# Resolving duplicate edges in a matmul's exponents, and re-planning which weight parts are split, in a one-core graph layer pair

### What is the reference?

```python
# layer 0, graph: 16 heads; seven 1024x1024 weights (q, k, v, iq, ik, iv, o)
mask = full((N, N), -inf).at[src, dst].set(softplus(etw)[edge_type - 1])   # last duplicate wins
mask[i, i] = softplus(etw)[3] where it is still -inf
scores = einsum('hnd,hmd->hnm', q2, k2) * scale + mask
x = x + softmax(scores) @ v2 @ wo.T + bo
# layer 0, feed-forward: 1024 -> 4096, 12 butterfly steps, gelu, 12 butterfly steps, 4096 -> 1024
h = layernorm(x) @ W_exp + b_exp
x = x + butterfly(gelu(butterfly(h, up) + up_bias), down) @ W_con + b_con + down_bias
# layer 1, graph: 4 heads, W_down to 256, edge softmax over all edges and loops, W_up to 1024
e = einsum('ehd,hd->eh', leaky(xl[src] + xr[dst]), att)
p = exp(e - segment_max(e, dst)[dst])
x = x + segment_sum(p / denom[dst] * xl[src], dst) @ W_up
# layer 1, feed-forward
x = x + (layernorm(x) @ weight.T + pooled @ disha)
```

### What does the change do?

- Of duplicate edges, each group of 32 edges is resolved by comparing an edge with the next 31 of its own group (`near`, loaded from memory, with -1 beyond the group). Across groups, the later one's type code is given a larger power of two (`scale`), so that the sum in the matmul has the last edge's code in its leading bits; it is read back by shifts.
- `src_live` goes: the second layer uses all edges, and its pair logits are multiplied by `share`, one over the number of duplicates.
- 33 of the 56 graph parts are split instead of 20; which parts they are is now listed. There are four buffers for split parts instead of three.
- Coefficients 0 and 1 are loaded behind slabs 11 and 16 instead of 5 and 8; the softplus moves later on ScalarE; the second bias row is loaded after the first was added.
- `up1` follows expansion slabs 4, 6 and 7 instead of 3, 5 and 7, and its eviction moves by one slab.

```diff
-NSPLIT = 3
+NSPLIT = 4
 def split_parts(slab):
     if slab < GNN_SLABS:
-        return (0, 0, 2, 1, 0, 0, 1, 1, 3, 3, 2, 1, 3, 3)[slab]
-    return 3 if slab == STREAM else PARTS
+        return ((), (2, 3), (1, 2, 3), (1, 2, 3), (1, 2, 3), (1, 3), (1, 3), (1, 2, 3),
+                (0, 1, 2), (0, 1, 2), (0, 1), (0,), (0, 1, 2), (0, 1, 2))[slab]
+    return (0, 1, 2) if slab == STREAM else (0, 1, 2, 3)
...
-                if i == 5:
+                if i == 11:
                     coef(0)
-                if i == 8:
+                if i == 16:
                     coef(1)
...
                     coef(3)
+                    sp.wait_ge(con_biased, 1)
+                    sp.dma_start(bcs[:], A["rows"][2:3, :].broadcast_to([T, D])).then_inc(bias_in, 16)
...
-            pool.wait_ge(slab_in[2], 16)
-            pool.dma_start(ends[:, :, :].bitcast(I32), A["ends"][None, :, :].broadcast_to([P, 2, EP])).then_inc(ends_in, 16)
+            for q in range(4):
+                pool.wait_ge(consts, 3 + q)
+                nc.gpsimd.iota(scale[32 * q:32 * q + 32, :], pattern=[[4 * P // LEVEL, ET]],
+                               base=128 + 4 * (q - MIDDLE), channel_multiplier=0).then_inc(consts, 1)
+            pool.wait_ge(consts, 7)
+            pool.wait_ge(slab_in[1], 16)
+            pool.dma_start(near[:], A["near"]).then_inc(near_in, 16)
...
-                if n >= 4 and n % 2 == 0:
-                    evac_up1((n - 4) // 2)
-                split_until(GNN_SLABS + n + 1, 2)
+                if n >= 5 and n % 2:
+                    evac_up1((n - 5) // 2)
+                split_until(GNN_SLABS + n + 1, 3)
...
-                if n >= 3 and n % 2:
-                    up1((n - 3) // 2)
+                if n >= 4 and n % 2 == 0:
+                    up1((n - 4) // 2)
+            up1(2)
             exp_turn(7)
...
-            parts_after = {3: (6, 0), 6: (7, 0), 12: (8, 0)}
-            for t in range(ET):
-                w = EP - t * P
-                step(nc.vector.scalar_tensor_tensor(out=junk[:, 0:w], in0=keys[:, t * P:EP], scalar=key_col[:, t:t + 1],
-                                                    in1=after[:, 0:w], op0=ALU.is_equal, op1=ALU.mult,
-                                                    accum_out=later[:, t:t + 1]))
-                if t == 3:
-                    take_turn(1, fmv[1], 1)
-                if t in parts_after:
-                    sub_until(*parts_after[t])
-            take_turn(2, fmv[2])
-
             nc.vector.tensor_tensor(src_hot[:], src_col[:, :, None].broadcast_to([P, ET, T]), nodes,
                                     ALU.is_equal).then_inc(hot_made, 1)
...
+            sub_until(3, 0)
+            dve.wait_ge(small_in, 32)
+            take_turn(0, fmv[0], 0)
+            sub_until(4, 0)
+
+            dve.wait_ge(near_in, 16)
+            nc.vector.scalar_tensor_tensor(out=key_col[:], in0=src_col, scalar=float(T), in1=dst_col,
+                                           op0=ALU.mult, op1=ALU.add)
+            step(nc.vector.scalar_tensor_tensor(out=near_key[:], in0=near[:, 0, :, :], scalar=float(T), in1=near[:, 1, :, :],
+                                                op0=ALU.mult, op1=ALU.add))
+            step(nc.vector.tensor_tensor(near_key[:], near_key[:], key_col[:, :, None].broadcast_to([P, ET, NEAR]),
+                                         ALU.is_equal))
...
+            step(nc.vector.tensor_reduce(later[:], near_key[:], AX.X, ALU.max))
+            sub_until(5, 0)
...
+            dve.wait_ge(consts, 7)
+            step(nc.vector.tensor_scalar(scale[:], scale[:], 23, None, ALU.logical_shift_left))
+            step(nc.vector.tensor_tensor(live_code[:], live_code[:], scale[:].bitcast(F32), ALU.mult))
...
+            take_turn(1, fmv[1], 1)
+            sub_until(7, 0)
+            take_turn(2, fmv[2])
             sub_until(9, 0)
-            nc.vector.tensor_tensor(src_live[:], src_hot[:], stands[:, :, None].broadcast_to([P, ET, T]), ALU.mult)
...
+            step(nc.vector.tensor_scalar(digit, mtmp[:, 0, :].bitcast(I32), 22, 7,
+                                         ALU.logical_shift_right, ALU.bitwise_and))
...
+            step(nc.vector.tensor_scalar(share[:], count[:], 1.0, None, ALU.max))
+            nc.vector.reciprocal(share[:], share[:])
...
-                sub_until(GNN_SLABS + min(n + 2, EXP_SLABS), 2)
+                sub_until(GNN_SLABS + min(n + 2, EXP_SLABS), 3)
...
             step(nc.vector.tensor_tensor(pr, bank[6][0:T, 0:H1 * T].rearrange("p (h t) -> p h t", t=T),
-                                         absent[:, None, :].broadcast_to([T, H1, T]), ALU.add))
+                                         share[:, None, :].broadcast_to([T, H1, T]), ALU.mult))
+            step(nc.vector.tensor_tensor(pr, pr, absent[:, None, :].broadcast_to([T, H1, T]), ALU.add))
```

More of the change, by code:

```diff
@@ L43 @@
 H1 = 4
+LEVEL = 32
+NEAR = LEVEL - 1
+MIDDLE = 25
 SLOTS = 3
@@ L70, in split_parts @@
     if slab < GNN_SLABS:
-        return (0, 0, 2, 1, 0, 0, 1, 1, 3, 3, 2, 1, 3, 3)[slab]
-    return 3 if slab == STREAM else PARTS
+        return ((), (2, 3), (1, 2, 3), (1, 2, 3), (1, 2, 3), (1, 3), (1, 3), (1, 2, 3),
+                (0, 1, 2), (0, 1, 2), (0, 1), (0,), (0, 1, 2), (0, 1, 2))[slab]
+    return (0, 1, 2) if slab == STREAM else (0, 1, 2, 3)
 def split_no(slab, part):
-    return sum(split_parts(i) for i in range(slab)) + min(part, split_parts(slab) if slab < STREAM + 2 else 0)
+    return (sum(len(split_parts(i)) for i in range(slab))
+            + (sum(c < part for c in split_parts(slab)) if slab < STREAM + 2 else 0))
 def part_of_split(n):
     slab = 0
-    while n >= split_parts(slab):
-        n -= split_parts(slab)
+    while n >= len(split_parts(slab)):
+        n -= len(split_parts(slab))
         slab += 1
-    return slab, n
+    return slab, split_parts(slab)[n]
 def program(nc, A, out):
@@ L108, in program @@
         dst_hot = sb("dst_hot", [P, ET, T], F32R)
-        src_live = sb("src_live", [P, ET, T])
+        src_hot = sb("src_hot", [P, ET, T])
         edge_cols = sb("edge_cols", [P, 3, ET], I32)
@@ L115, in program @@
         live = sb("live", [P, ET])
-        stands = sb("stands", [P, ET])
+        scale = sb("scale", [P, ET], I32)
         live_code = sb("live_code", [P, ET])
@@ L132, in program @@
         absent = sb("absent", [T, T])
+        share = sb("share", [T, T])
         stats = sb("stats", [T, 2, 6])
@@ L153, in mixes @@
             return [(name.format(n), shape, F32) for name, shape in MIX[skip:]]
-        up_low, early0, early1, up_high, dn_low, dn_high, ends, after, fm, fm_hi, fm_lo = phase(
+        up_low, early0, early1, up_high, dn_low, dn_high, near, near_key, _, fm, fm_hi, fm_lo = phase(
             *mixes(""),
-            ("ends", [P, 2, EP], F32),
-            ("after", [P, EP], BF16),
+            ("near", [P, 2, ET, NEAR], I32),
+            ("near_key", [P, ET, NEAR], F32),
+            ("between_1a", [P, 4290], BF16),
             ("fm", [P, 3, KD * T], F32),
@@ L163, in program @@
         early = (early0, early1)
-        keys, dst_bc = ends[:, 0, :], ends[:, 1, :]
-        junk = dst_bc.bitcast(BF16)[:, 0:EP]
-        *_, src_hot, dst_code, S3 = phase(
+        *_, dst_code, S3 = phase(
             *mixes("_1b"),
-            ("src_hot", [P, ET, T], F32),
+            ("between_1b", [P, ET, T], F32),
             ("dst_code", [P, ET, T], F32),
@@ L174, in program @@
             ("probs_by_source", [T, HEADS, T], F32))
-        *_, B0, B1, U, bias2 = phase(
+        *_, B0, B1, U = phase(
             *mixes("_2"),
@@ L179, in program @@
             ("B1", [P, NT, T], F32),
-            ("U", [P, HID], F32),
-            ("bias2", [T, D], F32))
+            ("U", [P, HID], F32))
         V, by_node = phase(
@@ L190, in program @@
         z_lo = z_lo[:, 0:NT * T].rearrange("p (n t) -> p n t", t=T)
-        hot_by_node, _, edge_rhs, lr_hi, lr_lo, alpha, small_fm, msg = phase(
+        hot_by_node, _, edge_rhs, lr_hi, lr_lo, alpha, scaled, node_fm, msg = phase(
             ("hot_by_node", [P, 2, NT * GRP], F32R),
@@ L198, in program @@
             ("alpha", [T, 2 * H1, T], F32),
-            ("small_fm", [P, 3, KD * T], F32),
+            ("scaled", [P, 2, BANK], F32),
+            ("node_fm", [P, 2, T], F32),
             ("msg", [P, 2, EL], F32))
@@ L211, in program @@
                                for f, n in ((fm, 3), (fm_hi, 2), (fm_lo, 2)))
-        sfm = [small_fm[:, i, :].rearrange("p (k t) -> p k t", t=T) for i in range(3)]
         src_by_node = hot_by_node[0:T, 0, 0:EL]
@@ L217, in program @@
         x_in = sem("x_in")
-        edge_in, ends_in = sem("edge_in"), sem("ends_in")
+        edge_in, near_in = sem("edge_in"), sem("near_in")
         small_in = sem("small_in")
@@ L281, in groups @@
             if c < 3:
-                return ((4 * c, 4, P, src_live[:, 4 * c:4 * c + 4, :]),)
-            return (ET - 1, 1, P, src_live[:, ET - 1:ET, :]), (ET, 1, T, ident[0:T, None, 0:T])
```

(70 more changed lines are left out.)

### Where does the old version spend its time?

How to read it: one execution, slowest core, us unless ns; L and a number is a source line. 1 busy time by engine, 2 the same in 40 slices (tenths; PEclk the granted TensorE clock), 3 DMA queues, 4 the chain that set the end, 5 groups by cost and what they waited for, 6 DMA issues and landing times.

```text
span 339.3 us, 4633 instructions
## 1 busy us (share of the span) xinstructions
PE 314.7 (93%) x1938; PEld 213.8 (63%) x1938; DVE 253.7 (75%) x338; ACT 146.3 (43%) x166; POOL 26.3 (8%) x26
## 2 busy tenths in 40 slices
PE   7899998999998989859997899999999999999996
PEld 6335434485845566537665698877776676878553
DVE  4445899958896888993779977778888887745683
ACT  1232003434362627752876428667666706320031
POOL 2340000000000000000000069000000002000000
PEclk9999999999999999996999699999999999999999
DMA  8999999998747688878876910248888883300001
GB/s 297 395 400 430 414 430 401 421 348 286 282 156 277 247 311 290 309 300 333 277 274 239 398 52 2 76 104 311 334 317 267 320 282 91 161 0 0 2 0 46
DMA packets 8196, 83.84 MB, mean 247 GB/s; under 512 B 1136, under 2 KB 1776, under 8 KB 3184
## 3 DMA queue, kind: packets, MB, share of 16 engines
q1 hardware_dynamic: 7424, 80.48, 62.9%
q10 hardware_dynamic: 608, 1.37, 1.7%
q0 software_dynamic: 144, 1.70, 1.2%
HBM read 83.15 MB, written 0.39 MB: 246 GB/s over the span
## 4 chain that ended last, share of the span: by engine, by line
PE 67%; DVE 15%; ACT 6%; DMA 5%; issue 5%; POOL 1%; DVEq 0%; POOLq 0%
PE bank L556 11%; PE bank L558 10%; PE bank L557 9%; PE bank L560 8%; PE bank L702 6%; DMA ends<-in_ends 4%; DVE part_lo L982 4%; DVE ends L1043 3%; PE bank L726 3%; PE bank L895 3%; ACT part_hi L428 3%; PE bank L567 3%; PE bank L790 2%; ACT U L275 2%; PE bank L869 2%
## 5 line engine op out<-in xcount | busy, mean ns | idle before, releaser
L982 DVE TENSOR_TENSOR part_lo<-ring,part_hi 128x1024 fp32r<-128x1024 f32 x91 | 111.9, 1247 | 38.3 <-ACT part_hi L428 36.7
L428 ACT CAST part_hi<-ring 128x1024 fp32r<-128x1024 f32 x91 | 94.4, 1048 | 96.1 <-PE bank L558 71.2
L556 PE MATMUL bank<-part_hi,xT_hi 128*96 128x512 f32 x96 | 41.2, 429 | 8.0 <-DVE part_lo L982 6.3
L558 PE MATMUL bank<-part_hi,xT_lo 128*96 128x512 f32 x96 | 38.3, 399 | 0.0
L557 PE MATMUL bank<-part_lo,xT_hi 128*96 128x512 f32 x96 | 38.2, 398 | 0.0
L560 PE MATMUL bank<-ring,fm 128*96 128x512 f32 x84 | 37.8, 592 | 0.0
L560 PE MATMUL bank<-ring,xT 128*96 128x512 f32 x64 | 28.5, 593 | 2.2 <-DMA ring<-in_stream 2.2
L556 PEld LDWEIGHTS bank<-part_hi,xT_hi 128*96 128x96 f32 x96 | 15.8, 164 | 18.0 <-DVE part_lo L982 7.4
L560 PEld LDWEIGHTS bank<-ring,fm 128*96 128x96 f32 x84 | 13.4, 163 | 17.9 <-issue 17.0
L567 PE MATMUL bank<-ident 128*128 128x128 f32 x160 | 21.3, 293 | 1.6 <-POOL ident L357 1.6
L567 PEld LDWEIGHTS bank<-ident 128*128 128x128 f32 x160 | 20.6, 207 | 3.2 <-POOL ident L357 1.6
(11 more groups left out here) (187 smaller groups left out, 458.9 us busy)
## 6 DMA issues: line engine op xcount, KB each, us to landing
ring<-in_stream SPq DMA_DIRECT2D x32, 2048.0 KB, 8.5
early<-in_coef SPq DMA_DIRECT2D x4, 992.0 KB, 8.8
ends<-in_ends POOLq DMA_DIRECT2D x1, 1664.0 KB, 14.2
by_node<-in_ends ACTq DMA_DIRECT2D x1, 1248.0 KB, 7.3
up_low<-in_coef SPq DMA_DIRECT2D x1, 1024.0 KB, 13.6
up_high<-in_coef SPq DMA_DIRECT2D x1, 1024.0 KB, 12.7
dn_low<-in_coef SPq DMA_DIRECT2D x1, 1024.0 KB, 9.0
dn_high<-in_coef SPq DMA_DIRECT2D x1, 1024.0 KB, 8.5
```

Source lines behind the costliest of these rows:

```text
L428: nc.scalar.copy(part_hi[:, n % NSPLIT, :], ring[:, slot_of(i), c * PART:(c + 1) * PART]).then_inc(hi_ready, 1)
L556: nc.tensor.matmul(b, lhs[1][:, tile, :], hi[:, cols], start=start, stop=False)
L558: mm = nc.tensor.matmul(b, lhs[2][:, tile, :], hi[:, cols], start=False, stop=stop)
L982: nc.vector.tensor_tensor(part_lo[:, n % NSPLIT, :], ring[:, slot_of(i), c * PART:(c + 1) * PART], part_hi[:, n % NSPLIT, :].bitcast(F32), ...
```

### How long did it take before?

| | |
|---|---|
| median of 3 runs | 340.39 us |
| profiled execution: time, span | 341.07 us, 339.3 us |
| PE busy | 314.7 us (93%) |
| DVE busy | 253.7 us (75%) |
| ACT busy | 146.3 us (43%) |
| POOL busy | 26.3 us (8%) |
| HBM read | 83.15 MB |
| mean granted clock of TensorE | 0.98 |

### Did it help?

Faster: a run takes 4.2% less time than it did.

The kernel after took 326.01 us (median of 4 runs, 323.87 to 328.06) against 340.44 us before: a ratio of 0.9576, with a 95% interval of 0.9511 to 0.9642, or 14.4 us less. The prediction was 331.0 us, with a range of 327.0 to 336.0 us: right in direction, and too small by a third.

The account below looks back on a forecast made before the run. TensorE was taken to bound the kernel where the change acts. Gains of 4.3 + 1 + 2.9 + 1.3 + 1.5 less 0.6 and 0.9 made 9.5 us, from 340.4 to 330.9 us; predicted 331.0 us, range 327.0 to 336.0 us.

Parts of the forecast that it names:

- The graph stage: Graph matmuls: each newly split part saves about 0.33 us of TensorE, so 13 more give 4.3 us.
- short waits that go with the duplicate search: Graph matmuls: about 1 us of TensorE's short waits disappears as VectorE loses the duplicate search.
- new waits behind denser splits: Graph matmuls: 0.9 us taken off the gain for added TensorE waits when more parts are split.
- the fourth buffer should shorten the other waits for low halves by perhaps 1.5 us, by estimate: Expansion: one more split buffer cuts TensorE's other waits for low halves by perhaps 1.5 us.
- The clock: Expansion: without the wait the first butterfly group takes 1.57 us instead of 2.83 us, if 2.4 GHz holds, saving 1.26 us.
- The place of the butterfly groups: Expansion: one slab more ahead of the first group removes its 2.91 us coefficient wait, and with it 1.26 us of clock.
- The second layer: Second layer's softmax path: one more VectorE operation costs about 0.6 us, by estimate.
- The way in which it might have ended slower: Graph matmuls: 13 splits each make TensorE wait 0.9 to 1.2 us, losing up to 13 us, about 344 us; slower 0.08.

### Why was the prediction right in direction and too small?

The prediction said 331.0 us, a gain of 9.4 us. The kernel took 326.0 us, against 340.4 us before: a gain of 14.4 us.

The main cause of the gain is that in the expansion TensorE stands idle for much less time waiting for VectorE, and no longer loses its clock by it. That stretch fell from 71.3 to 59.3 us, 12.1 of the 17.2 us between the two profiled executions: idle time from 10.0 to 3.6 us, and busy time for the same matmuls from 61.4 to 55.7 us with the granted clock at 1.00 instead of 0.92. Two edits share it. With the first butterfly groups put back where they were, and nothing else, the kernel took 332.1 us; with three buffers and the shorter reach of the splits put back, and nothing else, it took 332.2 us, against 326.0 us. The graph stage gave another 4.2 us, from 13 more split parts.

- **The graph stage: right in kind and size, in part by rounding.** The prediction priced a raw part at 1.72 us of TensorE and a split part at about 1.4 us, 0.33 us less, and so 13 more split parts at 4.3 us. The rows that it read, 72.12 to 73.57 us for the six matmuls of one split part, give 1.45 us, 0.27 us less than a raw part and 3.5 us in all (the first of the six starts is spaced wider than the others, at 0.23 us). The 0.33 us came by rounding, and was right: with the old list of 20 split parts put back, TensorE is busy for 4.28 us more. The prediction also took 1 us off for short waits that go with the duplicate search, and 0.9 us on for new waits behind denser splits. TensorE's idle time in the stage was 3.85 us before, 2.95 us with the new search and 20 split parts, and 3.75 us with the new search and 33: 0.9 us gone and 0.8 us new.
- **The step that failed: "the fourth buffer should shorten the other waits for low halves by perhaps 1.5 us, by estimate".** That term was mis-sized. Of waits for low halves there were 5.4 us in the expansion, six of them, in the trace of the kernel before, and 1.1 us are left; the 1.5 us came from no row. With three buffers and the shorter reach put back, the stretch is 7.5 us longer. With four buffers and the shorter reach it is 2.3 us longer, so the buffer alone gives 5.2 us: 2.8 us of idle time, and 2.4 us of busy time, since a low stretch of the clock came with three buffers and not with four. The reason is a chain of waits. With three buffers ScalarE could copy the next high half only after TensorE had given a buffer back, and it waited so 16 times in the stretch, 20.5 us; VectorE waited 9.2 us for ScalarE, and TensorE 5.6 us for VectorE. With a fourth buffer, and nothing else changed, ScalarE waited so 2 times, VectorE 4.5 us and TensorE 2.7 us. The longer reach (the splits run three parts ahead into the next slab and not two), to which the prediction gave no term, took TensorE's waits for low halves to 1.1 us.
- **The clock: right in kind, too small.** The prediction took 1.26 us, what the first butterfly group alone lost. The low stretch ran on past that group, from about 152 to 159 us, and a second one lay at the end of the expansion, where the last group took 2.82 instead of 1.57 us. With the long wait of the kernel before filled with unneeded matmuls, and nothing else, the waiting group started at the same moment and took 1.57 us, and the median fell by 3.6 us to 336.7 us (by the ratio, 0.9945, 1.9 us). In that profiled execution neither low stretch is there, and the expansion is 3.9 us shorter. The Trainium skill, "TensorE: Matmul & The Clock Gate", section "What's actually happening", says that "the default state is throttled, and activity releases the throttle"; this trace agrees, since the same group runs in 1.57 us behind filler matmuls and in 2.83 us behind 2.91 us of idleness.
- **The place of the butterfly groups: right in its sum, not in its terms.** The prediction gave the move 2.9 us for the wait and 1.3 us for the clock, 4.2 us. The wait of 2.91 us went. Moved alone, the groups gave 4.3 us by the medians and 4.6 us in the stretch, but as 1.8 us of idle time and 2.8 us of clock, since a wait of 1.17 us for a low half came up in place of the long one. That the sum fits is luck.
- **The second layer: right.** One more operation on its softmax path was put at 0.6 us. From the first matmul of W_down to the end it takes 61.25 instead of 60.56 us, 0.7 us more.
- **The way in which it might have ended slower**, a wait of about 1 us for each of the 13 more split parts, did not come: TensorE waited notably for one, 1.33 us.

Of the 17.2 us between the profiled executions, 4.4 to 4.9 us are clock: against a span of 339.3 us, the kernel before with its long wait filled has 334.9 us at a clock of 1.00, and without the filler 334.4 us at 1.00. At nearly full clock on both sides the change is worth 12.3 us. The medians are 14.4 us apart, since most executions after have a low stretch somewhere too (mean clock 0.989 to 0.995 in three of four). Those were not profiled. In the kernel with the old list of 20 split graph parts, whose expansion is scheduled alike, a low stretch lay at the end of the expansion, where the last group took 2.79 us; whether it is the same one stays open.

The shares of the edits also hold at about one clock, 0.993 to 0.995. The median spans of such executions are 336.5 us before (eight), 333.2 us with the butterfly groups moved alone (four), 330.4 us with the whole change but three buffers and the shorter reach (three), 325.5 us with the whole change but the shorter reach (three), and 323.7 us after (one): the fourth buffer gives 4.9 us in this row, and the longer reach 1.8 us.

### What carries over to other kernels?

Add up all waits of the limiting engine in a stretch before you cost a buffer; with in-order engines and a chain of three of them over one set of buffers, one more buffer can take away half of that sum (5.6 to 2.7 us here), and with a longer reach of the work ahead most of it (to 1.1 us). An edit that removes one wait can let the next come up in its place: with the butterfly groups moved alone, the long wait of 2.91 us went, and TensorE's idle time fell by 1.8 us only. Where the granted clock fell, cost all the work up to the point where it rises again, and look for every such stretch.

### What did the runs show of the hardware that was not expected?

- The granted clock behind the same wait falls in some executions and not in others. The last butterfly group of the expansion waited 1.62 to 1.64 us for ScalarE in five of the profiled kernels. It took 2.82 us in the kernel before and 2.79 us in the one with the old list of split graph parts, at the lower clock, and 1.57 us in the kernel after, in the one with the shorter reach and in the one with the long wait filled, which is shown here:

```profile
187.47 1.57 PE L702 MATMUL bank<-up_low,B 64*96 64x64 f32 x32 [1.63 <-ACT U L275]
```

- The kernel before had mean clocks from 0.978 to 1.00, and spans from 334.3 to 339.7 us with them; a single profile can mislead by 5 us.
- The low stretch behind a longer wait was not the longer one. Behind 2.91 us of idleness the clock was low for about 6.8 us and the group took 2.83 us; with the groups put back in the kernel after, behind 3.68 us, it was low for about 3.4 us and the group took 1.87 us. Each is one execution.
- With TensorE waiting less, the DMA engines are at a mean share of 0.96 and 389 GB/s in the expansion (0.80 and 301 GB/s before), and ScalarE waited three times for a slab to land, 1.8 us in all and once 1.5 us. That the ring of three slabs is near its limit there is argued from this and was not tested.
